# Cross attention: where the projections of a later layer run, and in which order the loads are issued

**Trace summary.** How to read it: one execution, slowest core, us unless ns; L and a number is a source line. 1 busy time by engine, 2 the same in 40 slices (tenths; PEclk the granted TensorE clock), 3 DMA queues, 4 the chain that set the end, 5 groups by cost and what they waited for, 6 DMA issues and landing times. The chain is left out here.

```text
span 2116.8 us, 38630 instructions
## 1 busy us (share of the span) xinstructions
PE 1850.5 (87%) x15222; PEld 984.8 (47%) x15222; DVE 1388.2 (66%) x2437; ACT 1100.3 (52%) x1573; POOL 968.3 (46%) x1021
## 2 busy tenths in 40 slices
PE   7986999869989999999999999999996594888678
PEld 3575888634433333333333333333332393666444
DVE  1444777759988888888888888888211352565522
ACT  2251566544256666666666656666774252555411
POOL 1001455469556667666667767677784100000000
PEclk9997999869989999999999999999998656899889
DMA  5002444674411221211112111100110103543000
GB/s 206 1 1 60 116 121 117 141 119 125 124 37 32 45 48 27 43 42 33 42 27 48 38 32 40 43 24 16 41 41 11 58 1 97 200 145 130 19 1 9
DMA packets 103179, 132.20 MB, mean 62 GB/s; under 512 B 8879, under 2 KB 94707, under 8 KB 102644
## 3 DMA queue, kind: packets, MB, share of 16 engines
q1 hardware_dynamic: 102148, 128.39, 22.9%
q10 hardware_dynamic: 864, 1.51, 0.2%
HBM read 89.78 MB, written 38.55 MB: 61 GB/s over the span
## 5 line engine op out<-in xcount | busy, mean ns | idle before, releaser
L1094 DVE TENSOR_REDUCE c_top<-c_ps 128x1 f32<-128x500 f32 x1344 | 827.4, 670 | 122.5 <-PE c_ps L855 97.6
L777 POOL TENSOR_SCALAR c_values<-c_values 125x896 f16<-125x896 f32 x768 | 719.7, 937 | 334.0 <-ACT c_values L1283 301.1
L1283 ACT ACTIVATE c_values<-c_ps 125x896 f32<-125x896 f32 x768 | 660.7, 915 | 352.2 <-PE c_ps L923 351.8
L935 PE MATMUL c_ps<-c_values,c_total 125*32 125x448 f32 x3072 | 369.3, 552 | 1.5 <-POOL c_values L777 1.5
L855 PE MATMUL c_ps<-kx,c_qx 64*128 64x500 f16 x1152 | 305.5, 387 | 21.1 <-DVE c_top L1094 11.1
L923 PE MATMUL c_ps<-c_qx,kx 64*125 64x448 f16 x1536 | 269.8, 362 | 4.1 <-ACT c_values L1283 3.9
L855 PEld LDWEIGHTS c_ps<-kx,c_qx 64*128 64x128 f16 x1152 | 76.0, 93 | 267.0 <-DVE c_top L1094 176.6
L797 PE MATMUL c_ps<-shared_w,c_rows 128*125 128x256 f32 x768 | 186.4, 386 | 0.0
L1775 DVE TENSOR_SCALAR c_clipped<-c_ps 125x896 f32<-125x896 f32 x96 | 104.0, 1089 | 89.8 <-PE c_ps L1690 88.1
L797 PEld LDWEIGHTS c_ps<-shared_w,c_rows 128*125 128x125 f32 x768 | 147.6, 192 | 25.1 <-issue 0.4
L1926 POOL MEMSET f_select<- 8x1408 f32 x1 | 1.3, 1261 | 335.6 <-POOLq L66 335.6
(11 more groups left out here) (274 smaller groups left out, 2089.4 us busy)
## 6 DMA issues: line engine op xcount, KB each, us to landing
c_rows<-in_ctx_T SPq DMA_DIRECT2D x96, 250.0 KB, 5.3
kx<-k_parts SPq DMA_DIRECT2D x192, 93.8 KB, 3.8
v<-c_halves SPq DMA_DIRECT2D x48, 265.6 KB
c_v<-v SPq DMA_DIRECT2D x8, 1593.8 KB
k_parts<-c_parts SPq DMA_DIRECT2D x48, 250.0 KB, 2.6
k_T<-c_kback SPq DMA_DIRECT2D x48, 250.0 KB
c_kT<-k_T SPq DMA_DIRECT2D x8, 1500.0 KB
f_wgu<-in_f_Wgu SPq DMA_DIRECT2D x2, 1408.0 KB, 10.5
```

Of the source, the lines that this page charges most:

```text
L777: nc.gpsimd.tensor_scalar(probs[:, n % SLOTS], expo[:, n % SLOTS], ROUND_AT, 1.0, ALU.add, ALU.mult).then_inc(s["rounded"], 1)
L935: nc.tensor.matmul(ps[32 * g:32 * g + 32, 3, 0:TOKENS], total[:], expo[:, n % SLOTS, g % 2, :], start=(at == 0), stop=False, skip_group_ch ...
L1094: nc.vector.tensor_reduce(top[:, pair % 2, tile, at:at + 1], ring(n)[:, 0:BLOCK], AX.X, ALU.max)\
L1283: nc.scalar.activation(expo[:, n % SLOTS], ps[0:KP, 4 + 2 * (n % 2):6 + 2 * (n % 2), 0:TOKENS], ACT.Exp, scale=UNSCALE, bias=LN255).then_i ...
```

**Old kernel.**

| what | us |
|---|---|
| time, median of 3 runs | 2118.14 (2116.51 to 2120.32) |
| the profiled execution's own time | 2118.8 |
| its span, first to last instruction | 2116.8 |
| units stage, up to the last projection | 176 to 408 |
| T = 4 to 25, up to the first `Exp` | 432 to 593 |
| T = 26 to 191, both passes | 593 to 1491 |
| T = 192 to 217, second pass of the last pair | 1491 to 1611 |

**Task.**

```python
q = (x @ Wq + bq).reshape(1, B * N, H, hd)              # every token sees every context row
kv = (cond @ Wkv + bkv).reshape(1, -1, 2, H, hd)
q, k = _fq_sym(q * scale, axis=-1), _fq_sym(k, axis=-1)  # to 127 steps of a head's largest value
v = _fq_sym(v, axis=2)                                   # to 127 steps of a column's largest value
attn = softmax(q @ k^T)
attn = _fq_unsigned(attn, axis=-1)                       # to 255 steps of a row's largest weight
out = attn @ v @ Wp + bp
...
k1 = ctx_2048 @ Wk.T + bk                                # layer 1's cross attention: same context,
v1 = ctx_2048 @ Wv.T + bv                                # so it can be projected ahead of its layer
```

**Change tried.**

- `side_halves`: 42 units in T = 4 to 24, two units (eight parts) in each T, two parts at each of the four places; none in T = 25 to 191; the last 6 units stay in T = 192 to 215.
- The 168 early parts leave the ring. K parts go to PSUM banks 4 and 5, V parts to 6 and 7, which the second pass uses only from T = 26. PE waits there until all early parts are taken.
- K's early parts are taken by ACT (an `Identity` with the bias), alternating with the 48 value steps; V's by DVE. Three buffers for K and three for rows instead of two; the stores have semaphores of their own.
- SP: rows of three units ahead, each load issued in front of the V store; in `flush` only the first two quarters of keys, the rest in T = 3 and 5; the constant rows in T = 8; pair 1's keys in T = 10, 13, 16 and 19.
- `turn_queries` and `take_queries` come one unit later: on PE behind unit 3's projection, on ACT behind unit 3's `keep_v`. `q_mixed` is filled in units 6 and 11. DVE's `ones` memsets come first. `value_scale` moves to T = 3, and POOL's six sums behind all 48 scalings.

```diff
-SIDE_FROM, SIDE_EARLY, SIDE_LATE = 4, 20, 6
-SIDE_MID = 4 * (UNITS - SIDE_EARLY - SIDE_LATE)
+SIDE_FROM, SIDE_EARLY, SIDE_LATE, SIDE_EACH = 4, 42, 6, 2
+EARLY_PARTS = 4 * SIDE_EARLY
+K_SLOTS, V_SLOTS, ROW_SLOTS = 3, 2, 3
...
-    if SIDE_FROM <= T < SIDE_FROM + SIDE_EARLY:
-        return [4 * (T - SIDE_FROM) + i for i in range(4)]
-    if mid <= T < PAIRS * BLOCKS:
-        return [4 * SIDE_EARLY + i for i in range(SIDE_MID)
-                if T == mid + i * (PAIRS * BLOCKS - mid) // SIDE_MID]
+    late, each = T - PAIRS * BLOCKS, 4 * SIDE_EACH
+    if SIDE_FROM <= T < SIDE_FROM + SIDE_EARLY // SIDE_EACH:
+        return [each * (T - SIDE_FROM) + i for i in range(each)]
...
-        if (what, i) in SIDE_PLACES and sides:
-            yield "side", sides.pop(0)
+        for _ in range(SIDE_EACH):
+            if (what, i) in SIDE_PLACES and sides:
+                yield "side", sides.pop(0)
...
-        VALUES_AT = 5
+        VALUES_AT = 3
...
-                    for c in range(CHUNKS - 1):
-                        sp.wait_ge(cs["stored"], (c + 1) * (UNITS // CHUNKS // 2) * 32)
-                        load_keys(sp, k, 0, c)
+                    sp.wait_ge(cs["stored"], (UNITS // CHUNKS // 2) * 32)
+                    load_keys(sp, k, 0, 0)
...
-                max_rows_of_ones(1)
-                for c in range(CHUNKS):
-                    load_keys(sp, k, 1, c)
+                def load_in_first_pass(T):
+
+                    for c in (2, 3):
+                        if T == 2 * c - 1:
+                            sp.wait_ge(cs["stored"], (c + 1) * (UNITS // CHUNKS // 2) * 32)
+                            load_keys(sp, k, 0, c)
+                    if T == 8:
+                        max_rows_of_ones(1)
+                    if T in (10, 13, 16, 19):
+                        load_keys(sp, k, 1, (T - 10) // 3)
...
                         else:
+                            if m + ROW_SLOTS < UNITS:
+                                load_unit(m + ROW_SLOTS)
                             sp.dma_start(k.v1.rearrange("(t p) n -> p t n", p=KP)[:, 2 * m:2 * m + 2, :],
...
-                    if i % 8 == 3 and i > 8:
-                        sum_values(i // 8 - 1)
-                sum_values(KT // 16 - 1)
+                for group in range(KT // 16):
+                    sum_values(group)
...
                 def step(r, u):
                     project(r, u)
+                    if isinstance(r, int) and (r, u) == (0, 3):
+                        turn_queries()
                     behind(turn, r, u, 3)
...
-                rounds(pe, step, after={(0, 0): query, (0, 2): turn_queries})
+                rounds(pe, step, after={(0, 0): query})
...
-                    ring_free(n)
+                    if part < EARLY_PARTS:
+
+                        bank, done = ps[:, 4 + 2 * kind + half, :], s["v_given" if kind else "k_given"]
+                        if m == 0 and kind == 1:
+                            pe.wait_ge(cs["placed"], UNITS)
+                        if m > 0:
+                            pe.wait_ge(s["v_taken" if kind else "k_taken"], 2 * (m - 1) + half + 1)
+                    else:
+                        n = place["side", part]
+                        bank, done = ring(n), s["given"]
+                        ring_free(n)
...
+                def take_side_keys(j):
+                    m, half = j // 2, j % 2
+                    act.wait_ge(s["k_given"], j + 1)
+                    if m >= K_SLOTS and half == 0:
+                        act.wait_ge(k_stored[m % K_SLOTS], (m // K_SLOTS) * 16)
+                    nc.scalar.activation(side_k[:, m % K_SLOTS, half, :], ps[:, 4 + half, 0:UNIT], ACT.Identity,
+                                         bias=side_bk[:, half:half + 1]).then_inc(s["k_taken"], 1)
...
+                for i in range(2 * SIDE_EARLY):
+                    if i < KT // V_STEP:
+                        value_steps(i)
+                    take_side_keys(i)
```

More of the change, by code:

```diff
@@ L487, in ring_places @@
                 n += 2 if what == "pair" else 1
-            elif what in ("maxima", "side", "fold"):
+            elif what in ("maxima", "fold") or what == "side" and i >= EARLY_PARTS:
                 at[what, i] = n
@@ L612, in load_unit @@
                 def load_unit(m):
[L613 to L616, removed]
+                    before = m - ROW_SLOTS
+                    if before >= SIDE_EARLY:
+                        sp.wait_ge(s["given"], place["side", 4 * before + 3] + 1)
+                    elif before >= 0:
+                        sp.wait_ge(s["v_given"], 2 * before + 2)
+                    sp.dma_start(rows[:, m % ROW_SLOTS], ctx_src[:, :, m * UNIT:(m + 1) * UNIT])\
+                        .then_inc(side_loaded[m % ROW_SLOTS], 16)
                 def max_rows_of_ones(slot):
@@ L893, in side @@
                 def side(part):
-                    n = place["side", part]
                     m, kind, half = part // 4, part // 2 % 2, part % 2
-                    a = m % 2
+                    a = m % ROW_SLOTS
                     if part == 0:
@@ L907, in side @@
                         else:
-                            last = nc.tensor.matmul(ring(n)[0:KP, 0:D],
+                            last = nc.tensor.matmul(bank[0:KP, 0:D],
                                                     rows[:, a, c, half * KP:(half + 1) * KP],
                                                     side_w[:, 1, c, :], start=(c == 0), stop=(c == C2 - 1))
-                    last.then_inc(s["given"], 1)
+                    last.then_inc(done, 1)
                 def score(n):
@@ L1140, in take_side @@
                 def take_side(part):
-                    if part == 0:
-                        first_values()
-                    n = place["side", part]
                     m, kind, half = part // 4, part // 2 % 2, part % 2
-                    a = m % 2
-                    dve.wait_ge(s["given"], n + 1)
-                    if m >= 2 and part % 4 == 0:
-                        dve.wait_ge(side_stored[a], (m // 2) * 32)
+                    if part < EARLY_PARTS:
+                        if kind == 0:
+                            return
+                        if part == 2:
+                            first_values()
+                        dve.wait_ge(s["v_given"], 2 * m + half + 1)
+                        bank, done = ps[:, 6 + half, :], s["v_taken"]
+                    else:
+                        n = place["side", part]
+                        dve.wait_ge(s["given"], n + 1)
+                        bank, done = ring(n), s["taken"]
                     if kind == 0:
-                        last = nc.vector.tensor_scalar(side_k[:, a, half, :], ring(n)[:, 0:UNIT],
+                        if m >= K_SLOTS and half == 0:
+                            dve.wait_ge(k_stored[m % K_SLOTS], (m // K_SLOTS) * 16)
+                        last = nc.vector.tensor_scalar(side_k[:, m % K_SLOTS, half, :], bank[:, 0:UNIT],
                                                        side_bk[:, half:half + 1], None, ALU.add)
                     else:
+                        if m >= V_SLOTS and half == 0:
+                            dve.wait_ge(v_stored[m % V_SLOTS], (m // V_SLOTS) * 16)
                         last = nc.vector.tensor_tensor(
-                            side_v[:, a, half, :, 0:HD], ring(n)[0:KP, 0:D].rearrange("p (h e) -> p h e", e=HD),
+                            side_v[:, m % V_SLOTS, half, :, 0:HD],
+                            bank[0:KP, 0:D].rearrange("p (h e) -> p h e", e=HD),
                             side_bv[:].rearrange("p (h e) -> p h e", e=HD), ALU.add)
-                    last.then_inc(s["taken"], 1)
+                    last.then_inc(done, 1)
                 def take_fold(pair):
@@ L1258, in take_queries, with value_steps @@
                         nc.scalar.activation(q_halves_T[:, i], q_turned[:, i], ACT.Copy).then_inc(cs["q_out"], 1)
-                rounds(act, step, flush, {(0, 2): take_queries})
-                for i in range(KT // V_STEP):
+                rounds(act, step, flush)
+                def value_steps(i):
                     act.wait_ge(cs["v_times"], i + 1)
```

76 lines of the change are left out of this document (45 added, 31 removed).

**Forecast.** It took TensorE to bound the units stage, and in the bulk TensorE with a side part, VectorE without. Terms -114 + 32 + 2.5 - 7 = -86.5 took 2118.8 to 2032 us; 8 in 10 range 2010 to 2056.

**Effect.** The kernel now needs 3.4% less time.

The changed kernel takes 2045.86 us (median of 4 runs, 2044.35 to 2049.54) against 2119.23 for the kernel before in the same comparison: a ratio of 0.9656, 95% interval 0.9636 to 0.9676. That is 73.4 us less, where 86.5 were forecast: inside the range of 8 in 10 (2010 to 2056), and 0.9 outside forecast A's own (2018 to 2045). The profiled execution took 2049.54, its span is 2047.4. The marks in the two traces are the first reduction of T = 0 (412.87 and 404.56), of T = 4 and of T = 26, and the end of the last reduction for T = 192.

A forecast was written before the change was run, and what follows sets the result against it.

The forecast's parts named there:

- forecast A: Whole kernel: the prediction's main case, 2032 us, own range 2018 to 2045, 60 in 100.
- The bulk: T = 26 to 191: 88 parts leave, each costing 1.31 us of its T; 114 us less.
- Rival C: Bulk: only PE's time of a part comes back, T's settle near 4.8, gain 90; 2056 us; 9 in 100.
- The first pass: T = 4 to 25: 168 parts, eight a T, PE sets the pace; 193 us against 161, +32.
- A T: First pass, T = 4 to 24: float32 parts 7.40 us plus five product places, taken as 8.7 (8.0 to 9.5).
- The constant rows: First pass, T = 8: one late row load behind the constant rows costs 3 us.
- Rival B: First pass: PE hides every change of height, a T is 8.0, 15 us less, 2017; 17 in 100.
- Rival D: First pass: context rows land late, a T takes 10.0 us, +27, 2059; 10 in 100.
- Rival E: Bulk: PE's short waits lower its granted clock, making the kernel slower; 2163 us at 0.85; 4 in 100.
- Value scale: T = 3: DVE's reciprocal and its wait for POOL move there from T = 5; +2.5 us.
- the units stage with its handover: Before T = 0: earlier first matmul, unit 3 in PE's gap, shorter DVE handover; -7 us (-3 to -12).
- From T = 192 on: T = 192 to 217 keeps its 24 parts: no change in time, 0.

The follow-up runs named there:

- ten_units_back: Changed kernel with ten units (40 parts) spread singly over T = 27 to 191 again; ratio 0.9788 to the kernel before.
- ones_in_units: Changed kernel with the second key slot's constant rows issued in the units stage, not in T = 8; ratio 0.9607 to the kernel before.
- ones_full_v3: Changed kernel, constant rows issued in units stage, pair 0's products of T = 4 to 23 on 128 rows, third V buffer; ratio 0.9558 to kernel before.
- keys_spread: ones_full_v3 with pair 1's 24 key loads spread over T = 10 to 21, two in each; 2021.26 us, ratio 0.9547 to the kernel before.
- two_swings: Changed kernel with products and parts reordered in T = 4 to 24, halving the changes of height; ratio 0.9611 to the kernel before.
- load_order_alone: Kernel before with only the change's order of loads; ratio 0.9978 to the kernel before.

**Why the prediction was right or wrong.**

**The bulk** (-114; -112.4): right, by its mechanism and its price. `ten_units_back` gave 1.31 a part once more. Rival C (T's near 4.8) falls: 103 of the 163 intervals between "mixed" products there are 4.5 us, 47 are 4.7.

**The first pass** (+32; +44.8): the mechanism was right, TensorE paces it, ScalarE and POOL do not; two terms were too small.

- *A T: 8.7 taken, 9.09 measured, 8.2 us over 21 T's.* The product places were put between 0.22 and 0.31 and are all at 0.31, which makes 0.24 of the 0.39. The 0.22 had been read from a bias matmul on all rows; the row of the very product that was to be costed had shown 0.31 and should have decided. The other 0.15 is in the parts: 1.93 for V ahead of a 64-row product, and 1.80 ahead of "mixed", not 1.73.
- *The constant rows: 3 taken, 6.9 measured* (T = 9: 15.99 - 9.09). I had costed one late row load. Behind the two DMAs the next issues were slow too, and the V store they held up kept VectorE from its buffers; `ones_in_units` gave 8.1 back by moving the two.
- Of the rest, 2 us of half clock was 1.7 (T = 4: 10.83), and T = 25 took 5.7 for 5.5.

8.2 + 3.9 of the 12.8 missing are these two terms; the 0.7 left is in other late T's (T = 10 took 9.85). Two of the prediction's own signs missed with them: a T at 8.5 to 8.95, and the first `Exp` 27 us later (592.6 and 631.3, 39 later).

**Rival B** (8.0 a T) falls by the timeline. Its rule in the Trainium skill (TensorE: Matmul & The Clock Gate, step 1 of Part 2) was that weight loads are pulled ahead of running matmuls where row groups don't conflict or the load goes to the background buffer. The trace of the changed kernel agrees with it for one product and not for the other: the weight load of a 64-row product starts with the product itself, 509.99, while that of "mixed" starts 0.21 us ahead of its matmul, 514.13 and 514.34. Both stand behind float32 matmuls on all 128 rows.

```profile
509.99 0.09 PEld L872 LDWEIGHTS c_ps<-kx,c_qx 64*128 64x128 f16 x1 [0.32 <-issue]
...
514.13 0.10 PEld L891 LDWEIGHTS c_ps<-kx,x_T 128*128 128x128 f16 x1
```

A full-height product uses every row that the matmul before it uses, and its load ran ahead all the same (`ones_full_v3`: 437.14, its matmul at 437.35); with such products a T fell to 8.31. So rows in common are not what kept the 64-row load back; the change of height is what goes with it here.

```profile
437.14 0.10 PEld L876 LDWEIGHTS c_ps<-kx,x_T 128*128 128x128 f16 x1
```

**Rival D** (rows late everywhere, T at 10.0) held only at T = 9; behind the key loads it held once a T was down to 8.31 (`ones_full_v3`). **Rival E** falls: the granted clock of the bulk is 0.99, as before.

**Value scale** (+2.5; +2.4) and **the units stage with its handover** (-7; -8.3): right within 1.3. The mechanism is as foreseen: unit 3 ran in the gap (start at 196.67), TensorE still waited 5.01 us, and unit 4 began at 207.35 at half clock (granted 0.50 from 207.4 to 208.0, full again from 211.2): 3.40 us for its first eight matmul records, which take 1.89 in a unit at full clock.

```profile
206.53 1.02 PE L825 MATMUL c_ps<-ident_h,c_halves 125*128 125x125 f16 x8 [5.01 <-ACT kx L1299]
207.35 0.64 PE L807 MATMUL c_ps<-shared_rows,c_ones 125*125 125x512 bf16 x1
207.77 3.40 PE L812 MATMUL c_ps<-shared_w,c_rows 128*125 128x256 f32 x8
```

**From T = 192 on** (0; +4.2): 0.85 was not foreseen and is the change's (below). The rest goes with this execution, the slowest of the four, and no run shows its cause: from the last `Exp` to the end it took 510.6 us, the kernel before 506.4, and the ten other kernels, whose code there is the same but for the number of clears, 502.7 to 506.6.

**What to carry to other kernels.**

Moving work to where its engine is idle was worth what the timeline of the two kinds of T said it was, and the price of a T was best read from the row of the very instruction, not from a similar one. On TensorE, before spreading matmuls between others, look whether they use the same number of rows: padding the short ones with zeros made a T 8.31 us instead of 9.09, though more was streamed. Taking away a wait that sums to 44 us can gain nothing when another one stands behind it: take it away and see whether the end moves. And where no matmul waits, look at the weight loads: in `keys_spread` the last waits for rows showed only there.

**What the runs showed of the hardware.**

A change between 128-row and 64-row matmuls costs on both sides: the float32 matmuls ahead of a 64-row product took 1.89 to 1.93 (changed kernel) instead of 1.70 to 1.73 (`ones_full_v3`), and the product's place 0.31 instead of 0.21. That it is the change, and not the 64 rows, is shown by `two_swings`: the same products with half the changes took 0.60 less a T.

In the first pass the issue of a DMA takes some 0.37 us on SP, but 3.7 to 3.8 behind the two DMAs of the constant rows (3.4 and 3.85 in `load_order_alone`). Why an issue waits there was not measured; that it goes with these two was, by moving them: in `ones_in_units` no issue in T = 8 or 9 takes over 0.40.

Semaphores have a price at the phase change. POOL clears them one by one: 111 clears from 1637.15 to 1644.96 in the kernel before, 119 from 1564.61 to 1573.27 in the changed one, which holds eight more. That is 0.85 us more in which the other engines wait. ScalarE's first instruction behind it, before and after, had stood idle for 8.40 and 9.25 us:

```profile
1645.32 1.28 ACT L1399 ACT_TABLE_LOAD   x1 [8.40 <-PEq L66]
```

```profile
1573.63 1.28 ACT L1456 ACT_TABLE_LOAD   x1 [9.25 <-PEq L66]
```
